# Dense and grouped items of a mixture-of-experts layer in another order, with slot positions found during attention

**Trace summary.** One profiled execution on the slowest core, in us unless ns is written; L12 is line 12 of the kernel. 1 busy time (PEld: TensorE's weight loads), 2 busy tenths in 40 slices (PEclk: granted clock), 3 DMA queues, 4 the chain that ended last, 5 costly groups with the idle time before them and its releaser, 6 DMA issues. The chain is left out here.

```text
span 1056.9 us, 23949 instructions
## 1 busy us (share of the span) xinstructions
PE 856.9 (81%) x8133; PEld 530.5 (50%) x8133; DVE 721.8 (68%) x1386; ACT 549.6 (52%) x1033; POOL 584.6 (55%) x674
## 2 busy tenths in 40 slices
PE   4989888898898878888888258788889878888875
PEld 2555555555555444444444147777775434344442
DVE  1457676676876689876877237777435888778785
ACT  3565455454656454544544125555555665656454
POOL 6254565645741237778877124444446766667562
PEclk8999898898998899999999769999999999999897
DMA  4042433514200012222222148899981111121111
GB/s 139 13 190 69 178 106 115 187 36 175 65 9 2 7 26 56 51 55 52 54 57 54 22 99 205 202 208 196 200 173 31 42 37 48 38 55 41 42 38 36
DMA packets 148878, 90.03 MB, mean 85 GB/s; under 512 B 89073, under 2 KB 141489, under 8 KB 146737
## 3 DMA queue, kind: packets, MB, share of 16 engines
q1 hardware_dynamic: 140592, 72.03, 26.4%
q0 software_dynamic: 8192, 16.79, 5.7%
HBM read 25.07 MB, written 44.04 MB: 65 GB/s over the span
## 5 line engine op out<-in xcount | busy, mean ns | idle before, releaser
L856 ACT ACTIVATE v_z<-ps 128x512 f32<-128x512 f32 (+1 forms) x256 | 151.9, 593 | 247.6 <-PE ps L1583 145.0
L628 POOL TENSOR_TENSOR k_st<-w_in,q_st 88x512 f16<-88x512 f32 (+1 forms) x124 | 146.8, 1184 | 208.8 <-ACT q_st L862 185.3
L862 ACT ACTIVATE q_st<-w_in 128x512 f16<-128x512 f32 (+1 forms) x256 | 159.6, 624 | 75.3 <-DVE w_in L1204 70.6
L1182 DVE TENSOR_TENSOR v_z<-v_z,ps 128x512 f32<-128x512 f32 x176 | 120.6, 685 | 58.7 <-PE ps L1583 52.9
L637 POOL DMA_INDIRECT slot_rows_in<-xrow,sum_r x128 | 131.7, 1029 | 36.5 <-issue 34.8
L1581 PE MATMUL ps<-x2t_hi,w_hi 128*128 128x512 f16 x384 | 150.0, 391 | 1.9 <-DVE v_z L1182 1.7
L1583 PE MATMUL ps<-x2t_hi,w_lo 128*128 128x512 f16 x384 | 149.8, 390 | 0.0
L1582 PE MATMUL ps<-x2t_lo,w_hi 128*128 128x512 f16 x384 | 149.7, 390 | 0.0
L648 POOL DMA_INDIRECT stage<-slot_rows_out,sum_r x128 | 126.7, 990 | 36.9 <-issue 30.8
L1581 PE MATMUL ps<-q_st,w_hi 128*128 128x512 f16 x184 | 72.9, 396 | 73.5 <-POOL k_st L628 38.3
L954 DVE TENSOR_REDUCE negmax<-ps 128x8 bf16<-128x1024 f32 x64 | 78.3, 1223 | 74.8 <-PE ps L1356 70.8
(11 more groups left out here) (190 smaller groups left out, 1803.9 us busy)
## 6 DMA issues: line engine op xcount, KB each, us to landing
slot_rows_in<-xrow SPq DMA_DIRECT2D x16, 1024.0 KB, 7.2
w_in<-w_all_dram SPq DMA_DIRECT2D x48, 184.0 KB, 3.2
slot_rows_out<-x2tf SPq DMA_DIRECT2D x16, 256.0 KB, 2.5
slot_rows_out<-xn SPq DMA_DIRECT2D x16, 256.0 KB, 3.4
slot_rows_out<-o_t SPq DMA_DIRECT2D x16, 256.0 KB, 2.9
slot_rows_out<-v_st SPq DMA_DIRECT2D x16, 256.0 KB, 2.7
stage<-w_hi SPq DMA_DIRECT2D x176, 8.0 KB
p_s<-w_lo SPq DMA_DIRECT2D x176, 8.0 KB
```

The source lines that it names most:

```text
L628: g.tensor_tensor(h_lo[at[0], at[1], :], h_f[at[0], at[1], :], h_hi[at[0], at[1], :], ALU.subtract).then_inc(s_hl, 1)
L856: a.activation(sg[rows, k, :], bank(k)[rows, :], ACT.Silu).then_inc(s_sg, 1)
L862: a.activation(h_hi[rows, k, :], h_f[rows, k, :], ACT.Copy).then_inc(s_hh, 1)
L1182: v.tensor_tensor(gu[:, k, :], sg[:, k, :], bank(2 + k), ALU.mult).then_inc(s_gup, 1)
```

**Timings so far.**

| | before |
|---|---|
| device time, median of 3 | 1054.74 us (1052.14 to 1059.22) |
| profiled execution: its time | 1059.04 us |
| profiled execution: its span | 1056.9 us |
| TensorE matmuls busy | 856.9 us (81%) |
| VectorE busy | 721.8 us (68%) |
| ScalarE busy | 549.6 us (52%) |
| GpSimd busy | 584.6 us (55%) |
| granted TensorE clock, mean | 0.939 |

**Computes.**

```python
x = x + xattn(layernorm(x), ctx, ctx, mask, Wq, bq, Wk, bk, Wv, bv, Wo, bo)   # 16 heads of 8
h = layernorm(x)
# routing: 64 experts in 8 groups; 4 groups kept by the sum of their two best; 8 experts kept
scores = sigmoid(h @ gate_w.T); choice = scores + gate_bias
topk_idx = top_k(where(group kept, choice, 0), 8)
topk_w = 2.5 * scores[topk_idx] / sum(scores[topk_idx])
rw = zeros(T, 64).at[topk_idx].add(topk_w)
def mlp(x, g, u, d): return silu(x @ g.T) * (x @ u.T) @ d.T
routed = einsum('eth,te->th', mlp(h, Wg[e], Wu[e], Wd[e]) for all 64 e, rw)     # inner width 88
x = x + routed + mlp(h, Sg, Su, Sd)                                             # inner width 176
```

**Change tried.** The order becomes 60 dense items, 8 shared, 64 grouped, 124 dense (60 + 8 + 64 + 124 = 256). Four further parts:

- The counts, ends, places and offsets that sort the rows are computed in chunk 6 instead of in and after chunk 7. The rows are made from `xn2`, already normalised in each chunk, and 28 of the 128 scatters are issued in chunk 7; the other 100 are spread over items 2 to 61. The zero rows come from one 512-byte row, read again and again.
- `h_lo` of dense expert blocks is made by VectorE before the grouped items; behind them every second one is GpSimd's. Before, every fourth was GpSimd's throughout.
- The weight of a row is found by adding the expert's rank to its scaled weight, taking the 8 largest and removing the rank, in place of comparisons with all 64 keys.
- ScalarE weighs gathered rows one at a time, spread over the items; VectorE's sum of a token tile comes in two halves and a third step.

The 352 weight copies on SyncE, what they wait for and their place in SyncE's queue are not touched. `xs` and `ys` are the DRAM buffers of slot rows.

```diff
 NT = -(-NT // (2 * TG)) * (2 * TG)
 NGR = NT // TG
 DM = NC - SC
-N_GROUPS = DM // 2 * RB
-N_SHARED = N_GROUPS + NGR
-N_LAST = N_SHARED + SC * RS
-NI = N_LAST + DM // 2 * RB
+N_SHARED = RB + RS + SB + 1
+N_GROUPS = N_SHARED + SC * RS
+N_LAST = N_GROUPS + NGR
+NI = N_LAST + DM * RB - N_SHARED
 XB = 4
 ZR = NT * SL // (128 * ST)
+ZL = ZR // (NC - 3)
+ZF = ZR - ZL * (NC - 3)
+ROW_STEPS = 7
+EARLY = (3, 3, 3, 4, 4, 4, 4, 3)
...
+        zeros = sb("zeros", [128, 2 * D], F16)
+        v8 = sb("v8", [128, ST, TK], F32)
+        idx = sb("idx", [128, ST * TK], I32)
+        first_b = sb("first_b", [NE, 128], F16)
...
-        key = sel_s[:, :, :, :].rearrange("p a j t -> p (a j t)").bitcast(F32).rearrange("p (i e) -> p i e", e=NE)
+        key = rwt[:, :].bitcast(F32).rearrange("p (i e) -> p i e", e=NE)
...
-        ROW_UNITS = (1, 2, 5, 6)
-        COMBINE = [min(NI + 1, N_LAST + 6 + (i + 1) * (2 * RB - 4) // ST) for i in range(ST)]
+        def spread(n, first, last, count):
+
+            if not first <= n < last:
+                return range(0)
+            return range((n - first) * count // (last - first), (n + 1 - first) * count // (last - first))
+
+        def row_weighing(n):
+            return spread(n, N_LAST + 10, NI - 2, ST * TK)
+
+        def slot_bank(k):
+            return bank(4 if k else 7)
...
-            return N_GROUPS <= n < N_SHARED
+            return N_GROUPS <= n < N_LAST
 
         def dense_at(n):
 
             if N_LAST <= n < NI:
-                return DM // 2 + (n - N_LAST) // RB, (n - N_LAST) % RB
-            return (n // RB, n % RB) if n < N_GROUPS else (None, None)
+                return divmod(n - N_LAST + N_SHARED, RB)
+            return divmod(n, RB) if n < N_SHARED else (None, None)
...
-            return m is None or j < RS or (j - RS) % RU == RU - 1
+            return m is None or j < RS or n >= N_LAST and j % 2 == 1
...
             def clear_rows(k):
-                sp.dma_start(xs_z[bass.ds(k, 1)].squeeze(0), xrow[:, :, :].rearrange("p i d -> p (i d)")).then_inc(s_zero, 16)
+                sp.dma_start(xs_z[bass.ds(k, 1)].squeeze(0), zeros[:, :].unsqueeze(1).to_broadcast([128, ST, 2 * D])).then_inc(s_zero, 16)
...
                 store_group(g)
-                if g == 12:
-                    store_dense(1)
             store_sparse(0)
+            store_dense(1)
             store_sparse(1)
             store_dense(2)
             store_sparse(2)
...
+            def scatter(i, k):
+                done = i * TK + k
+                if done == 0:
+                    pool.wait_ge(s_idx, 1)
+                    pool.wait_ge(s_xrl, SC)
+                    pool.wait_ge(s_zero, 16 * ZR)
+                wait(pool, s_scat[done % 8], 16 * (done // 8))
+                g.indirect_dma_start(xs[:, :], bass.IndirectOffsetOnAxis(ap=idx[:, done:done + 1], axis=0),
+                                     xrow[:, i, :], None).then_inc(s_scat[done % 8], 16)
...
-                    if not nxt and u in ROW_UNITS:
-                        row_low(ROW_UNITS.index(u))
+                    if u == 4 and prev and (not isinstance(c, int) or c <= SC):
+                        row_low(c - 1)
+                    if not nxt:
+                        for e in range(sum(EARLY[:u]), sum(EARLY[:u + 1])):
+                            scatter(e // TK, e % TK)
...
-            SPREAD = ST * TK
-            first, last = 6, N_GROUPS - 4
+            early = sum(EARLY)
             for n in range(NI):
                 if by_pool(n):
                     low(n)
@@ -657,13 +683,10 @@
                     deviation2(NC - 1)
                 if n == RS + 1:
                     x2t_low(NC - 1)
-                if first <= n < last:
-                    for e in range((n - first) * SPREAD // (last - first), (n + 1 - first) * SPREAD // (last - first)):
-                        scatter(e // TK, e % TK)
-                if N_LAST + 1 <= n < NI - 3:
-                    a0, a1 = N_LAST + 1, NI - 3
-                    for e in range((n - a0) * SPREAD // (a1 - a0), (n + 1 - a0) * SPREAD // (a1 - a0)):
-                        gather(e // TK, e % TK)
+                for e in spread(n, 2, N_SHARED + 2, ST * TK - early):
+                    scatter((early + e) // TK, (early + e) % TK)
+                for e in spread(n, N_LAST + 1, NI - 14, ST * TK):
+                    gather(e // TK, e % TK)
...
             def sparse_rows(i):
 
-                if i == 0:
-                    act.wait_ge(s_xt, NC)
-                    act.wait_ge(s_zero, 16 * ZR)
-                wait(act, s_xrl, i)
-                for b in range(CB):
-                    col = slice(i * CB + b, i * CB + b + 1)
-                    ins = a.activation(xn[:, b, :], x2[:, i * CT + b * D:i * CT + (b + 1) * D], ACT.Identity,
-                                       bias=shift2[:, col], scale=rstd2[:, col])
-                ins.then_inc(s_xf, 1)
-                act.wait_ge(s_xf, i + 1)
-                a.activation(xrow[:, i * CB:(i + 1) * CB, 0:D], xn[:, :, :], ACT.Copy).then_inc(s_xh, 1)
+                act.wait_ge(s_xn2, i + 1)
+                a.activation(xrow[:, bass.ds(i * CB, CB), 0:D], xn2[:, :, :], ACT.Copy).then_inc(s_xh, 1)
...
+                    if isinstance(c, int) and c == NC - 2:
+                        if u == 1:
+                            copy_sums("count", n_sb[:, :], slice(0, NE), slice(0, 2), s_cn, 1)
+                        if u == 3:
+                            copy_sums("ends", end_sb[:, :], slice(0, NE), slice(0, 1), s_en, 1)
+                        if u in (4, 5):
+                            h = u - 4
+                            copy_sums("places", key[:, h * ST // 2:(h + 1) * ST // 2, :].rearrange("p i e -> p (i e)"),
+                                      slice(0, 128), slice(0, 512), s_po, h + 1)
+                        if u == 6:
+                            copy_sums("offsets", off_f, slice(0, 2), slice(0, NT), s_of, 1)
...
-            def weigh_rows(i):
-                act.wait_ge(s_gat[i % XB], 16 * TK * (i // XB + 1))
-                act.wait_ge(s_w8, ST)
-                for k in range(TK):
-                    rows8 = gbuf[:, i % XB, k, :]
-                    ins = a.activation(rows8, rows8, ACT.Copy, scale=w8[:, i * TK + k:i * TK + k + 1])
-                ins.then_inc(s_gw, 1)
+                a.activation(y_b[g % XB][:, :, :].rearrange("p b d -> p (b d)"), slot_bank(g % 2), ACT.Copy).then_inc(s_ya, 1)
+
+            def weigh_row(i, k):
+                if k == 0:
+                    act.wait_ge(s_gat[i % XB], 16 * TK * (i // XB + 1))
+                    act.wait_ge(s_w8, 1)
+                rows8 = gbuf[:, i % XB, k, :]
+                a.activation(rows8, rows8, ACT.Copy, scale=w8[:, i * TK + k:i * TK + k + 1]).then_inc(s_gw, 1)
...
-                for i in range(ST):
-                    if n == COMBINE[i]:
-                        weigh_rows(i)
+                for e in row_weighing(n):
+                    weigh_row(e // TK, e % TK)
...
+                    if isinstance(c, int) and c == NC - 2:
+                        if u == 1:
+                            count_tiles()
+                        if u == 3:
+                            find_ends()
+                        if u in (4, 5):
+                            make_keys(u - 4)
+                        if u == 5:
+                            find_places()
+                        if u == 6:
+                            keep_offsets()
...
-            def row_weights(i, step):
-
+                v.tensor_copy(y_b[g % XB][:, :, :].rearrange("p b d -> p (b d)"), slot_bank(g % 2)).then_inc(s_yv, 1)
+
+            def row_weights(c, step):
+
+                four = slice(c * CB, (c + 1) * CB)
+                order_b = order_f[:, :].unsqueeze(1).to_broadcast([128, CB, NE])
+                scale = 2.0 ** 16
+                made = c * ROW_STEPS + step
+                wait(dve, s_wp, made)
                 if step == 0:
-                    link(v.tensor_tensor(eq_a, key[:, i, :].unsqueeze(1).to_broadcast([128, TK, NE]),
-                                         v8[:, i, :].unsqueeze(2).to_broadcast([128, TK, NE]), ALU.is_equal))
+                    dve.wait_ge(s_rwa, SC)
+                    ins = v.scalar_tensor_tensor(w_a, rw_all[:, four, :], 0.25, order_b, ALU.mult, ALU.add)
                 if step == 1:
-                    dve.wait_ge(s_rwa, SC)
-                    link(v.tensor_tensor(eq_b, eq_a, rw_all[:, i, :].unsqueeze(1).to_broadcast([128, TK, NE]), ALU.mult))
+                    ins = v.tensor_tensor(w_e, w_a, order_b, ALU.subtract)
                 if step == 2:
-                    v.tensor_reduce(w8[:, i * TK:(i + 1) * TK], eq_b, AX.X, ALU.add).then_inc(s_w8, 1)
+                    ins = v.scalar_tensor_tensor(w_b, rw_all[:, four, :], 0.25, w_e, ALU.mult, ALU.subtract)
+                if step == 3:
+                    ins = v.scalar_tensor_tensor(w_b, w_b, scale, order_b, ALU.mult, ALU.add)
```

(166 more changed lines are left out.)

106 lines of the change are left out of this document (51 added, 55 removed), and 7 rows, old and new, of the table USES.

**Forecast.** SyncE's 352 down-weight copies were taken to hold the groups until 618.8 us, with serial work behind: 618.8 + 171.4 grouped + 310 dense + 8 tail = 1108 us; predicted 1106 us, range 1088 to 1124 us.

**After the run.** Run time went up by 1.2%.

The changed kernel takes 1070.76 us (median of 4, 1068.59 to 1076.28) beside 1056.98 us before (median of 4): a ratio of 1.0124, 95% interval 1.0091 to 1.0157. It is slower, as forecast, but far less so than the 1106 us forecast. The profiled execution has a span of 1074.5 us (1056.9 before); the difference of the spans is 17.6 us.

The account below looks back on a forecast made before the run.

Parts of the forecast that it names:

- The start of the groups: SyncE's queue: the 352 copies still stand ahead of the grouped loads, so groups start near 618 us again.
- The wait: TensorE before the groups: 68 items last to about 530 us, so its wait grows from 30 to near 88 us.
- Work moved out of attention's last chunk: Attention: work moved from its last chunk into chunk 6 about cancels.
- The grouped stage as before: TensorE's grouped stage behind 618.8 us: takes 171.4 us, as in the kernel before.
- The last stage: TensorE behind the groups: 124 dense items at about 2.5 us, down from 2.62 us, 310 us in all.
- the forecast sum of 1108 us: Serial sum behind the groups' start: 618.8 + 171.4 + 310 + 8 = 1108 us.
- the tail: End of the kernel, behind the 124 dense items: 8 us.
- The other side: Copies relieved, ending by 530 us; 30 us wait goes, time near 1025 us; faster by over 1%: chance 0.05.
- The 2.33 us: TensorE's dense items ahead of the groups, kernel before: 92 items from about 373 us took 2.33 us each.

**Why the direction was right and the size was not.**

The main cause of the measured outcome is SyncE's queue. The 352 copies of down weights, about 0.73 us apiece, begin when attention ends and hold the first grouped load until 616 us, whatever order TensorE's items have. (In the variants with all the copies it was 603 to 614 us, as attention ended earlier.) The change leaves TensorE 68 items to do in that time in place of 92, and its wait grows from 30.1 to 97.8 us. With the 176 copies of the low halves left out of the changed kernel the wait was gone and the time 968.1 us in one execution, 103 us less; with the groups put back behind 88 dense and 8 shared items, and the rest of the change kept, the kernel took 1022.8 us, 48 us less than changed and 3.7% less than before. So the other parts of the change are worth about 37 us by themselves, and moving the groups forward costs about 48 us as long as all the copies are made.

Point by point:

- The start of the groups. The forecast put it near 618 us again; it was 619.9 us. Right, and for the reason given: with all 352 copies it followed their end in every variant of the changed kernel, from 607.0 to 619.9 us, and with 176 it fell to 516.3 us.
- The wait. Forecast 88 us, measured 97.8 us. TensorE reached the groups at about 522 us, not 530, since its 68 items, 8 of them shared, took only 2.41 us each from 358.0 us on. That costs nothing, since the queue sets the start.
- Work moved out of attention's last chunk into the chunk before it was taken to cancel. The copies began at 356.5 us before and at 358.2 us after; in the variants of the changed kernel they began at 345.1 to 355.3 us, so this term is smaller than the differences between executions.
- The grouped stage as before, 171.4 us forecast, 169.7 us measured. Right.
- The last stage, 124 items at 2.5 us, 310 us. This is the step that failed: it took 280.3 us, 2.26 us an item, and 29.7 us of the 33.5 us between the forecast sum of 1108 us and the span of 1074.5 us lie here. The rest is the tail, 4.7 us for 8, and the grouped stage, less 1.1 us of later start.
- The other side, copies paced by something that the change relieves: it did not come. The copies took 257 to 258 us in both kernels.

Why the last stage was mis-sized: the forecast took the 2.62 us of the old last stage as a rate and granted 0.12 us for finer weighings and fewer low parts on VectorE. But 2.62 us was no rate; it held 16 stalls, one for each token tile, in which ScalarE weighs the tile's eight rows in one block and VectorE then sums them in one block. With weighings and sums bunched again in the changed kernel, and all else kept, the last stage took 312.7 us, 2.52 us an item. So the forecast's 2.5 us is what the stage costs with the blocks left in, now spread over 124 items in place of 92. Taking the blocks apart saved 32.4 us of the stage between the profiled executions and 27 us between the medians, 1.7 to 2.0 us a token tile, where the forecast had 0.12 x 124 = 15 us for everything. About half of the cost is ScalarE's block: with the weighings alone bunched, 15 of the 27 us came back. The low parts gave nothing: with GpSimd's share of them put back the last stage took 277.7 us against 280.3. Nor did TensorE's long rest, since without the rest the stage took 280.2 us.

How the fall from 2.62 to 2.26 us divides is not fully shown. If the blocks cost the old stage the same 32.4 us, 241.0 - 32.4 = 208.6 us leaves 2.27 us for each of its 92 items, an estimate that would explain nearly all of it. But with the groups put back behind 96 items and the blocks still apart, an item of the last stage took 2.43 us. In that kernel 1.54 gathers fall on an item, in the changed kernel 1.17 and in the kernel before 1.45, and GpSimd was busy or between gathers for 142 of 150 us. So a longer last stage also gives GpSimd room for the gathers, and the two gains overlap.

Rows that show the blocks were there before the change: 14 sums of 1930 ns with 14.6 us of VectorE's waiting for the weighings ahead of them, nearly 3 us in one item on the engine that feeds ScalarE, beside a first stage that has no such blocks and took 2.42 us an item (66 items from 400 to 560 us). The 2.33 us that the forecast had for that stage divides the time from 373 us on by all 92 items, though the first of them began at 359.3 us.

In sum, the changed order puts 32 more dense items behind the groups, 72 us at 2.26 us each, and takes the 8 shared ones away, 17 us; the shorter items give back 33 us on the 92 that stood there before, and the rest of the timeline 4 us. That leaves the 18 us by which the profiled span grew. The items ahead of the groups can become shorter too, and it does not show while the copies last: with the groups put back, TensorE did 96 items (8 of them shared) in 216 us (351.4 to 567.4), 2.25 us each, where before 92 items took 229 us (359.3 to 588.7), 2.49 us each; it then waited 47 us instead of 30.

**What to carry to other kernels.**

Before a stage is moved forward, find what releases its first operation and read the whole queue that this stands in: a chain of small copies that starts at a fixed event gives the stage an earliest time, and everything moved from ahead of it to behind it is added to the end. Here the change as a whole took 68 us off the span with half of the copies left out, and added 18 us with all of them; what the order alone gives with a shorter queue was not run. With the copies halved, the queue's next wait, for the scatters, ended only 7 us before TensorE arrived.

A mean time per item that holds periodic blocks is not a rate: take the blocks out by their number before scaling it to another number of items. Here a block of 2.4 us on ScalarE and one of 1.9 us on VectorE together cost 1.7 to 2.0 us for each token tile, although ScalarE was busy for only about 60% of that stage and VectorE for about 80%. With the same work in pieces of at most about 1 us, the item took 2.26 us, beside 2.42 us in the first stage, which has GpSimd's scatters in place of that work.

**What the runs showed of the hardware.**

The copies' pace did not change with what ran around them. By source line in the kernel before (least, median and longest ns, first and last start):

```profile
L437 SPq DMA_DIRECT2D stage<-w_hi x176: 682/684/885, 356.5 to 484.2; - x176
L437 SPq DMA_DIRECT2D p_s<-w_lo x176: 684/684/1237, 485.0 to 613.5; - x176
```

Each moves 8 KB, and the median is 684 ns for both halves. A copy began every 0.73 us with 102 scatters beside them (219 copies from 400 to 560 us) and as much without any (the last 20 in 14.5 us). Between 590 and 612 us, with nothing else running, the DMA engines moved 11 GB/s at a busy share near 0.1. So it is the time for which each copy holds SyncE's queue, and not the bytes, that sets the pace. The Trainium skill, "DMA: Bandwidth & Descriptors", section Bandwidth, has the rule that transfers under 64 KB are descriptor-dominated. The low 11 GB/s of these 8 KB copies fits it; no run here changed the size of a copy. The same page, section Issuing engines are not separate DMA queues, calls the time that a sequencer takes to issue a DMA usually small relative to the DMA itself. For these copies the issuing is what counts: 684 ns of the queue each, with the DMA engines at a busy share near 0.1. How long one of them takes to land the profile does not show. Copies from a second queue were not tried here.

TensorE's clock fell behind short stops. In the kernel before, timeline, matmuls of 512 columns around the stop at 1040 us (rows between them left out):

```profile
1037.29 0.38 PE L1583 MATMUL ps<-x2t_hi,w_lo 128*128 128x512 f16 x1
1040.08 0.39 PE L1581 MATMUL ps<-q_st,w_hi 128*128 128x512 f16 x1 [2.41 <-DVE k_st L1194]
...
1041.54 0.63 PE L1581 MATMUL ps<-x2t_hi,w_hi 128*128 128x512 f16 x1
1041.97 0.63 PE L1582 MATMUL ps<-x2t_lo,w_hi 128*128 128x512 f16 x1
1042.39 0.63 PE L1583 MATMUL ps<-x2t_hi,w_lo 128*128 128x512 f16 x1
```

The matmuls behind the stop start 0.22 us apart; from 1041.5 us they start 0.43 us apart, which is 1.2 GHz in place of 2.4 GHz: the granted clock was 1.00 from 1030 to 1040 us and 0.50 from 1041.5 to 1044 us. The granted clock between 900 and 1000 us was 0.93 with the bunched sums and 1.00 in the changed kernel, so a stop can cost more than its own length. How much of the 1.7 to 2.0 us a token tile is this was not separated: with the bunching put back into the changed kernel the clock was 0.97 to 1.00 in windows of 50 us, which speaks for the stop itself as the larger part.
